# Recurrent layers of a four-layer cross-attention stack: GpSimd adds the four channel chunks of the first norm's inputs and squares, TensorE multiplies once per statistic, and the mean's place in TensorE's order moves

## The chip, the cores and the metric

One Trainium2 chip, one core of it. The metric is the device time of one execution in microseconds (us). Four engines do the arithmetic: TensorE (PE: matmuls; PEld is its weight load), VectorE (DVE), ScalarE (ACT) and GpSimd (POOL). SyncE (SP) issues the DMAs. Each engine runs its own instructions strictly in the order in which they are written and waits on counters (semaphores) that the other engines raise.

## The reference

Sixteen sequences of 100 tokens with 512 channels go through four layers. Layers 0 and 2 are attention layers. Layers 1 and 3, the recurrent ones, are where the change lies. Cut to what matters, one of them computes:

```
def _ln(x, w, b, eps=1e-05):
    m = x.mean(-1, keepdims=True)
    v = ((x - m) ** 2).mean(-1, keepdims=True)
    return (x - m) / jnp.sqrt(v + eps) * w + b
...
xa = _ln(x, ln1_w, ln1_b)
sx = jnp.concatenate([state[:, 1:2] - xa[:, :1], xa[:, :-1] - xa[:, 1:]], axis=1)
...
def step(s, rkvw):
    a = k_t[..., :, None] * v_t[..., None, :]
    out = jnp.einsum('bhi,bhij->bhj', r_t, u * a + s)
    s = a + w_t[..., :, None] * s
    return (s, out)
...
xc = _ln(x1, ln2_w, ln2_b)                     # the second norm
return x1 + sigmoid(xr2 @ Wfr.T) * (square(relu(xk2 @ Wfk.T)) @ Wfv.T)
```

The first `_ln` is the first norm, `step` the recurrence over the 100 tokens, the second `_ln` the second norm. Five mixes of `xa` and `sx` feed the projections in front of `step`; a norm per head, a gate, Wo and the residual lead from it to `x1`. The mean and the variance of the norm are taken over the 512 channels of each token.

## The kernel before

Channels lie on the 128 partitions, in four chunks (C = 4) of 128, so a tensor of one group is 128 x 4 x 200. A group is two sequences (N = 200 tokens); a layer has eight groups. The mean over the channels is a matmul with a 128 x 128 matrix whose entries are all 1/512 (`mean_w`): four matmuls, one per chunk, add up in PSUM (`pe_mean`, L235 to L238). The variance is four more over the squares (`pe_var`, L249 to L254). Between them DVE subtracts the mean (`dve_center`, L240 to L243), ACT squares (`act_square`, L245 to L247), and after the variance ACT takes Ln and Exp for the reciprocal root (L256 to L261) and DVE scales (L263 to L266).

The layer is a pipeline over turns, written out in `turns` (L435 to L447), and each engine has one body for a turn. Turn g treats three groups at once. Its `front` part does the first norm, the mixes and the first halves of the projections of group g+1. Its `rec` part runs the recurrence of group g. Its `back` part finishes the recurrence of group g-1 (head norm, gate, Wo, second norm), and its `tail` part does the feed-forward end of group g-2. There is one turn with the front alone (called the front-only turn below), then turn 0 (front and rec), turn 1 (front, rec, back), five loop turns 2 to 6 with all four parts (`Fori`, L443), and three turns that drain the pipe and have no front. So each layer has eight first norms, and the two layers have sixteen, ten of them in loop turns.

The order of work around the change is written by hand for each engine.

- DVE's turn is 16 steps, each a product (L670, k times v into PSUM) and a scan (L685, the recurrence). The products and scans are called product 0 to 15 and scan 0 to 15. Between step 0 and step 1 DVE copies a state column (L714) and centres the first norm (L717, which calls L243). The scaling of the first norm (L739, L266) comes between scan 2 and step 3, right behind the centring of the head norm (L737).
- POOL multiplies each scanned state with r (L1069, "r-product" 0 to 15 below), 128 x 800 elements each, and adds the token to the mixes (L1049). It holds an r-product back until DVE has finished the next product (L1059). The last r-product of a turn, number 15, waits for product 0 of the following turn (L1060 and L1061):

```
if n < 15:
    wait(pool, "kv", i, n + 2)
elif front:
    wait(pool, "kv", f, 1)
```

- PE sums pairs of r-products over the heads (`reduce`, L454 to L464, matmuls of L462). Reduce 6 and reduce 7 of a group fall into the next turn. All halves of the big projections go through `project_half` (L466 to L473, matmuls of L471), 8 matmuls each. The profile shows each fp32 matmul as two entries, so a half is x16, a statistic of four matmuls x8.
- At the top of a loop turn PE does, in this order: the mean of the first norm (L492), the first half of the feed-forward gate ("fr", L499), reduce 6 (L501), the second half of fr (L503), the first half of the feed-forward value ("fv", L506), the variance (L508), reduce 7 (L510), the second half of fv (L513), and the means of the head norm (`heads`, L520, matmuls of L478). In the turns 0 and 1 and in the front-only turn the mean is also the first thing.
- ACT takes the tanh of both halves of fr (L900), then squares the centred input (L906, L247), then does the norm's Ln and Exp.

Of the kernel before, what the change touches and what calls it, by code (L numbers as in the profile page):

```python
# [10 lines left out]
ALU = mybir.AluOpType  # L11
# [7 lines left out]
N = NB * L  # L19
# [12 lines left out]
class Signal:  # L32
# [4 lines left out]
    def __init__(self, sem, per):  # L37
        self.sem, self.per = sem, per
# [5 lines left out]
def ds(i, n):  # L44

    return bass.ds(i * n, n)
# [169 lines left out]
def norm_signals(core, name, per=2):  # L216

    return [core.new_signal(f"{name}_{n}", per) for n in ("mu", "cen", "sq", "var", "lnv", "rstd", "nrm")]
# [53 lines left out]
def project(pe, core, w, weight, src, k_chunks=C, m_chunks=range(C)):  # L272
# [20 lines left out]
    head_out=2, head_mean=1, head_centred=1, head_squares=1, head_var=1, head_log_var=1, head_rstd=1,  # L293
    head_normed=1, head_affine=4, gated=1, out_sum=2, x1=1,
    state0_in_xs2=1, xc=4, shift2=1, ffn_mix=8, ffn_k_sum=2, ffn_relu=2, ffn_squared=2, ffn_r_sum=2, ffn_tanh=2,
    ffn_v_sum=2, ffn_gated=2, group_done=1)

BACK = DM * 2

# [1 line left out]
class RwkvMemory:  # L301
# [4 lines left out]
    def __init__(self, core):  # L306
        r = Region(core.arena, core.own)
        start = r.at
        self.W = {}
        for n in ("r", "k", "v", "g"):  # L310
            self.W[n] = r.take(C, D)
        self.w1 = r.take(C, 5 * DM)
        self.w2 = r.take(D)
        self.low = r.take(D)
        self.td1 = r.take(C, DD)
        self.vec = r.take(17, C)
        middle = r.at
        self.s0 = r.take(C, 16, B)
        for n in ("o", "fr", "fk", "fv"):
            self.W[n] = r.take(C, D)  # L320
        self.start, q = start, C * D
        cuts = [start, start + q, start + 2 * q, start + 3 * q, start + 4 * q, middle]
        self.front_spans = list(zip(cuts[:-1], cuts[1:]))
        cuts = [middle + (r.at - middle) * n // 4 for n in range(5)]
        self.back_spans = list(zip(cuts[:-1], cuts[1:]))
        self.left_early = start + 4 * q + C * 5 * DM

        self.n1 = Norm(core, norm_signals(core, "rw1", 1), 0, 0, 7, 7).memory(r)
        self.xs = r.take(C, NB, E)
        self.sx, self.xx = r.take(C, N), r.take(C, N)  # L330
        self.tha, self.thl = r.take(N), r.take(N)
        self.xm = [r.take(C, N) for _ in range(5)]
        self.gt, self.rk, self.e1 = self.n1.s2, self.n1.yc, self.xm[1]

        self.r, self.g, self.bon = (r.take(C, N) for _ in range(3))
        self.k, self.v = (r.take(C, NB, E) for _ in range(2))
        self.we = r.take(2, 4, NB * E)
        self.spread = [r.take(2, 4, E) for _ in range(4)]
        self.kv = core.psum[:, 0:2, :].rearrange("p a b -> p (a b)")[:, 0:2 * 4 * E]

        self.ring = [r.take(4, NB * E) for _ in range(4)]
        self.n2 = Norm(core, norm_signals(core, "rw2", 1), 0, 0, 7, 7).memory(r, self.n1.rs)
        self.xs2 = r.take(C, NB, E)
        self.thr = r.take(C, N)

        self.xk2, self.ors, self.og2 = r.take(C, N), r.take(C, N), r.take(C, N)
        self.oc, self.osq = self.n2.yc, self.n2.s2
        self.sx2, self.xr2, self.ff, self.kk = self.ors, self.n2.yc, self.og2, self.n2.s2

        self.v_rows = core.dram["v_rows"]  # L350
        self.s = {n: core.new_signal("rw_" + n, per) for n, per in RWKV_SIGNALS.items()}


def rwkv(core, m, name, base, after):

    X, wide, dram, psum = core.X, core.wide, core.dram, core.psum
# [5 lines left out]
    def wait(eng, n, i, k=0):  # L362

        eng.wait_ge(m.s[n].sem, m.s[n].at(i, k))

    def sem(n):
        return m.s[n].sem

    def xg(g):

        return X[:, :, ds(g, N)]

    def seq(v):
        return v.rearrange("p c (b t) -> p c b t", b=NB)

    def pairs(v, cc):

        return v[:, 2 * cc:2 * cc + 2, :].rearrange("p c (b t) -> p (c b) t", b=NB)
# [13 lines left out]
    def chunk(b, j, a=0, z=P):  # L392

        return psum[a:z, b, j * N:(j + 1) * N]

    def item(n):

        cc, q, odd = n // 8, n % 8 // 2, n % 2
        return cc, q, 8 * odd + q, 2 * odd
# [35 lines left out]
    def turns(eng, body):  # L435

        core.wait_before(eng, after)
        wait(eng, "weights", occ + 1)
        body(base - 1, -1, front=True, rec=False, back=False, tail=False)
        wait(eng, "weights_back", occ + 1)  # L440
        body(base, 0, front=True, rec=True, back=False, tail=False)
        body(base + 1, 1, front=True, rec=True, back=True, tail=False)
        with eng.Fori(2, G - 1) as g:  # L443
            body(g + base, g, front=True, rec=True, back=True, tail=True)
        body(base + G - 1, G - 1, front=False, rec=True, back=True, tail=True)
        body(base + G, G, front=False, rec=False, back=True, tail=True)
        body(base + G + 1, G + 1, front=False, rec=False, back=False, tail=True)  # L447


    def tensor(pe):  # L450
        def body(i, g, front, rec, back, tail):
            f, b, t = i + 1, i - 1, i - 2

            def reduce(pair, j):  # L454

                wait(pe, "r_states", j, 2 * pair + 2)
                for n in (2 * pair, 2 * pair + 1):
                    cc, q, _, t0 = item(n)
                    rv = m.ring[n % 4].rearrange("p (h c) (b e) -> p h (c b) e", h=2, b=NB)
                    for h in range(2):  # L460
                        r0 = 32 * (t0 + h)
                        mm = pe.matmul(psum[r0:r0 + 32, 6, 0:2 * N], core.red_w[:, 24 - 8 * q:56 - 8 * q],  # L462
                                       rv[:, h, :, 0:L], start=q == 0, stop=q == 3)
                mm.then_inc(sem("r_states_sum"), 1)  # L464

            def project_half(n, src, h, bank, told):  # L466

                for j in range(2):
                    for k in range(C):
                        c = 2 * h + j  # L470
                        mm = pe.matmul(chunk(bank, j), m.W[n][:, k, c * P:(c + 1) * P], src[:, k, :], start=k == 0,  # L471
                                       stop=k == C - 1)
                mm.then_inc(sem(told), 1)  # L473
# [12 lines left out]
                                   start=True, stop=True)  # L486
                mm.then_inc(sem("mix_sum"), 1)

            if front:
                if tail:  # L490
                    pe.wait_ge(m.n2.lnv.sem, m.n2.lnv.at(t, 1))
                m.n1.pe_mean(pe, lambda c: X[:, c, ds(g + 1, N)], f)  # L492
            if tail:
                wait(pe, "ffn_mix", t, 8)
                if rec:
                    wait(pe, "mix_term", i, 20)
                elif back:
                    wait(pe, "bonus", b, 1)
                project_half("fr", m.xr2, 0, 4, "ffn_r_sum")  # L499
            if back:  # L500
                reduce(6, b)  # L501
            if tail:
# [1 line left out]

                wait(pe, "ffn_squared", t, 2)
                project_half("fv", m.kk, 0, 2, "ffn_v_sum")  # L506
            if front:
                m.n1.pe_var(pe, f)  # L508
            if back:
                reduce(7, b)  # L510

            if tail:
                project_half("fv", m.kk, 1, 3, "ffn_v_sum")  # L513
# [43 lines left out]
            if front:  # L557
# [5 lines left out]
                for k in range(C):  # L563
                    mm = pe.matmul(chunk(7, 1, BACK, BACK + DM), m.w1[:, k, P:P + DM], m.xx[:, k, :], start=k == 0,
                                   stop=k == C - 1)
# [55 lines left out]
            if front:  # L621
                wait(pe, "decay_hidden", f, 1)
                wait(pe, "mix_term", f, 16)
                for c in range(C):
                    mm = pe.matmul(chunk(4 + c // 2, c % 2), m.low[0:DD, c * P:(c + 1) * P], m.thl[0:DD, :], start=True,
                                   stop=True)
# [9 lines left out]
            if back:  # L636
# [6 lines left out]
                project_half("fk", m.xk2, 1, 3, "ffn_k_sum")  # L643

        turns(pe, body)


# [394 lines left out]

    def gpsimd(pool):
        def body(i, g, front, rec, back, tail):
            f = i + 1

            def add_token(x):
                wait(pool, "mix_term", f, 4 * x + 4)
                pool.tensor_tensor(seq(m.xm[x]), seq(m.xm[x]), m.xs[:, :, :, 1:E], ALU.add).then_inc(sem("mixed"), 1)  # L1049

            for n in range(16):
                if rec:
                    if n % 8 == 0:
                        wait(pool, "r", i, n // 8 + 1)
                    sv = m.ring[n % 4].rearrange("p (h c) (b e) -> p h (c b) e", h=2, b=NB)[:, :, :, 0:L]
                    rb = pairs(m.r, n // 8).unsqueeze(1).broadcast_to([P, 2, 2 * NB, L])
                    wait(pool, "states", i, n + 1)
# [4 lines that stand above are left out]
                if front and 8 <= n < 12:  # L1062
                    add_token(n - 8)
                if front and n == 13:
                    add_token(4)
                if rec:
                    if n == 13:
                        wait(pool, "kv", i, 16)
                    pool.tensor_tensor(sv, sv, rb, ALU.mult).then_inc(sem("r_states"), 1)  # L1069

        turns(pool, body)
# [1105 lines left out]
```

## Time and profile before

| what | value |
|---|---|
| median of three runs | 3159.27 us |
| the three runs | 3155.25 to 3165.43 us |
| the profiled execution, its own time | 3159.77 us |
| span of that execution in the trace | 3158.0 us |
| PE, DVE, ACT, POOL busy, share of the span | 91 %, 63 %, 43 %, 21 % |
| mean granted clock of PE | 0.956 of full speed |

The profile is one execution, recorded by the hardware profiler. All starts are microseconds from the start of the span. A row of the timeline gives start, length, engine, line of the kernel, operation, output and input with the shape, the number of instructions merged into the row, and in brackets the idle time before it and who ended it. The recurrent layers run from about 633 to 1310 us and from about 2439 us to the end.

### The profile page before, as it was taken

Reading aid. Unit: us, or ns where it says so; the run is one execution under the profiler, and the core shown is the slowest. Engines: PE = TensorE matmul, PEld = TensorE weight load, DVE = VectorE, ACT = ScalarE, POOL = GpSimd, SP = SyncE. Lnnn points to the kernel's source line nnn. Section 1 sums busy time; section 2 is a strip of 40 time slices with the busy share of each in tenths; the row PEclk is TensorE's granted clock in tenths of the full one; section 3 lists DMA queues with packets and bytes.
Section 4 is the critical chain, followed back from the end, with each engine's and each line's share of the span. In section 5 each row is a group of like instructions: output and inputs, shape, how many; then the busy total and the mean of one; then the engine's idle time right before and its main releaser. Section 6 shows DMA issues by size and latency. Waiting matters only on the chain.

```text
span 3158.0 us, 54224 instructions
## 1 busy us (share of the span) xinstructions
PE 2862.6 (91%) x18304; PEld 2232.6 (71%) x18304; DVE 1976.0 (63%) x4824; ACT 1365.7 (43%) x3457; POOL 664.9 (21%) x436
## 2 busy tenths in 40 slices
PE   7999998878999998689999998899988789999986
PEld 7555555866888887685455454899988668888866
DVE  2877877358999999334555555210100689999993
ACT  1888887533444443263444444321321234444432
POOL 0111110024444445100000000000000344444440
PEclk9999999988999999899999998899999889999998
DMA  2110100323333333100000000300001333333340
GB/s 104 36 34 22 34 32 3 126 65 97 91 90 89 89 89 100 59 27 20 20 28 19 19 28 1 147 0 0 0 0 78 88 90 90 89 89 90 91 118 22
DMA packets 96162, 182.78 MB, mean 58 GB/s; under 512 B 10122, under 2 KB 87498, under 8 KB 92462
## 3 DMA queue, kind: packets, MB, share of 16 engines
q1 hardware_dynamic: 96046, 181.27, 18.7%
q8 instruction: 68, 1.11, 0.1%
q14 instruction: 48, 0.39, 0.0%
HBM read 171.34 MB, written 9.90 MB: 57 GB/s over the span
## 4 chain that ended last, share of the span: by engine, by line
PE 66%; DVE 12%; issue 9%; ACT 8%; POOL 1%; DMA 1%; DVEq 0%; SPq 0%; ACTq 0%; POOLq 0%
PE psum L471 19%; PE psum L276 11%; PE psum L1820 6%; PE psum L1702 4%; PE psum L1265 3%; PE psum L462 3%; DVE psum L670 3%; ACT arena L1468 2%; ACT arena L2010 2%; PE psum L1757 2%; PE psum L1715 2%; PE psum L478 2%; PE psum L1277 2%; PE psum L252 2%; DVE arena L685 2%
## 5 line engine op out<-in xcount | busy, mean ns | idle before, releaser
L471 PE MATMUL psum<-arena 128*128 128x200 f32 x4096 | 773.2, 347 | 51.4 <-DVE arena L838 18.6
L471 PEld LDWEIGHTS psum<-arena 128*128 128x128 f32 x4096 | 723.4, 198 | 135.6 <-issue 79.3
L1069 POOL TENSOR_TENSOR arena<-arena 128x800 f32<-128x800 f32 x256 | 454.8, 1780 | 457.1 <-DVE psum L670 457.1
L685 DVE TENSOR_TENSOR_SCAN arena<-arena,psum 128x808 f32<-128x808 f32 x256 | 469.9, 1836 | 39.0 <-PE psum L462 23.8
L276 PE MATMUL psum<-arena 128*128 128x200 f32 (+1 forms) x2048 | 354.6, 336 | 14.7 <-POOLq L139 13.3
L276 PEld LDWEIGHTS psum<-arena 128*128 128x128 f32 x2048 | 351.6, 192 | 16.0 <-POOLq L139 13.3
L1468 ACT ACTIVATE arena<-arena 100x361 f32<-100x361 f32 x512 | 300.4, 590 | 87.5 <-DVE arena L1379 85.8
L1049 POOL TENSOR_TENSOR arena<-arena 128x800 f32<-128x800 f32 x80 | 140.5, 1756 | 868.3 <-DVE arena L693 692.1
L670 DVE TENSOR_TENSOR psum<-arena 128x808 f32<-128x808 f32 x256 | 280.1, 1094 | 5.8 <-DVE arena L685 0.5
L1379 DVE CUSTOM_DVE_ANT_0 arena<-psum,arena 100x361 f32<-100x361 f32 x512 | 254.1, 530 | 45.4 <-ACT arena L1468 37.9
L1265 PEld LDWEIGHTS psum<-arena 100*128 100x128 f32 x1536 | 146.3, 142 | 131.1 <-ACT arena L1480 60.3
L247 ACT ACTIVATE arena<-arena 128x800 f32<-128x800 f32 x56 | 48.7, 869 | 411.5 <-DVE arena L243 411.5
L1953 DVE SCALAR_TENSOR_TENSOR arena<-psum,arena 128x200 f32 (+1 forms) x32 | 11.4, 419 | 339.9 <-PE psum L276 339.9
L2010 ACT ACTIVATE arena<-arena 100x361 f32<-100x361 f32 x256 | 149.5, 586 | 147.0 <-DVE arena L1895 147.0
L1265 PE MATMUL psum<-arena 100*128 100x100 f32 x1536 | 189.5, 258 | 24.2 <-ACT arena L1480 23.9
L1757 PEld LDWEIGHTS psum<-arena 100*128 100x128 f32 x768 | 86.7, 145 | 166.0 <-issue 87.9
L1715 PE MATMUL psum<-arena 128*128 128x512 f32 (+1 forms) x384 | 189.4, 605 | 0.0
L1820 PE MATMUL psum<-arena 128*128 128x200 f32 x1024 | 176.6, 336 | 7.1 <-ACT arena L2032 7.1
L1702 PE MATMUL psum<-arena 128*128 128x361 f32 x512 | 180.2, 477 | 1.6 <-DVE arena L1851 1.5
L1820 PEld LDWEIGHTS psum<-arena 128*128 128x128 f32 x1024 | 175.9, 192 | 7.4 <-issue 7.4
L876 ACT ACTIVATE arena<-arena 128x8 f32 (+1 forms) x256 | 54.0, 212 | 267.7 <-DMA arena<-v_rows 266.5
L1757 PE MATMUL psum<-arena 100*128 100x100 f32 x768 | 117.0, 263 | 37.2 <-ACT arena L1999 23.0
(128 smaller groups left out, 4036.0 us busy)
## 6 DMA issues: line engine op xcount, KB each, us to landing
arena<-v_rows SPq DMA_DIRECT2D x512, 202.0 KB, 3.2
arena<-ctxT SPq DMA_DIRECT2D x32, 722.0 KB, 4.2
arena<-L_w SPq DMA_DIRECT2D x9, 1024.0 KB, 10.3
arena<-L_w SPq DMA_DIRECT2D x8, 1152.0 KB, 16.1
v_rows<-arena SPq DMA_DIRECT2D x32, 202.0 KB, 2.1
arena<-L_fc SPq DMA_DIRECT2D x4, 1024.0 KB, 7.8
arena<-L_pj SPq DMA_DIRECT2D x4, 1024.0 KB, 17.1
arena<-xT SPq DMA_DIRECT2D x4, 800.0 KB, 12.3
```

The costliest lines, as they stand in the source:

```text
L276: mm = pe.matmul(core.part(w, m), weight[:, k, m * P:(m + 1) * P], src(k), start=k == 0, stop=k == k_chunks - 1)
L471: mm = pe.matmul(chunk(bank, j), m.W[n][:, k, c * P:(c + 1) * P], src[:, k, :], start=k == 0, stop=k == C - 1)
L670: dve.tensor_tensor(m.kv.rearrange("p (h x) -> p h x", h=2), kb, m.spread[n % 4].rearrange("p h a e -> p h (a e)"), ALU.mult).then_inc(sem ...
L685: dve.tensor_tensor_scan(m.ring[n % 4].rearrange("p j e -> p (j e)"), m.we[:, cc].rearrange("p j e -> p (j e)"), m.kv, 0.0, ALU.mult, ALU. ...
L1069: pool.tensor_tensor(sv, sv, rb, ALU.mult).then_inc(sem("r_states"), 1)
L1265: mm = pe.transpose(bank[4 + 3 * (n % 2)][:, j * L:(j + 1) * L], pr[h % 8][0:L, j * P:(j + 1) * P], ident[0:L, 0:L])
L1379: dve.tensor_tensor_reduce(out=sm[n][0:L], in0=bank[n][0:L, 0:S], in1=nmask[u][0:L], scale=1.0, scalar=FLT, op0=ALU.add, op1=ALU.min, accu ...
L1468: act.activation(pr[k % 8][0:L, 0:S], sm[n][0:L], ACT.Exp, bias=nmx[0:L, k:k + 1], scale=-1.0, accum_out=den[0:L, k:k + 1]).then_inc(exp_r ...
L1702: mm = pe.matmul(bank[6 + c % 2][:, 0:S], Wk[:, k, c * P:(c + 1) * P], ctxt[u % 2][:, k, :], start=k == 0, stop=k == C - 1)
L1715: mm = pe.matmul(bank[6 + j % 2][0:n, :], ctxt[u % 2][:, k, a:a + n], Wv[:, k, :], start=k == 0, stop=k == C - 1)
L1757: mm = pe.transpose(bank[4][:, j * L:(j + 1) * L], pr[h % 8][0:L, j * P:(j + 1) * P], ident[0:L, 0:L])
L1820: mm = pe.matmul(part(2 + q % 2, m), fc[:, k, j * P:(j + 1) * P], norms[u].yc[:, k, :], start=k == 0, stop=k == C - 1)
```

## The change

GpSimd gets two folds per first norm, each of two additions. The first adds chunks 0 and 1 to chunks 2 and 3 (128 x 400) and then the two remaining chunks (128 x 200). The fold of the inputs stands at the start of POOL's turn and writes a new buffer `fold` by way of `n1.yc`. The fold of the squares stands ahead of r-product 2 and works in place. PE then multiplies once for the mean and once for the variance, and waits for the fold ahead of each. In loop turns the mean moves behind the first half of fr; the variance moves behind reduce 7 in all turns. A counter `folded` is added, four per group.

```
     ffn_v_sum=2, ffn_gated=2, group_done=1, folded=4)
...
         self.fold = r.take(N)
...
-            if front:
+            def front_mean():
+
                 if tail:
                     pe.wait_ge(m.n2.lnv.sem, m.n2.lnv.at(t, 1))
-                m.n1.pe_mean(pe, lambda c: X[:, c, ds(g + 1, N)], f)
+                wait(pe, "folded", f, 2)
+                pe.matmul(m.n1.mean_ps, core.mean_w, m.fold, start=True, stop=True).then_inc(m.n1.mu.sem, 1)
+
+            if front and not tail:
+                front_mean()
             if tail:
                 wait(pe, "ffn_mix", t, 8)
...
                 project_half("fr", m.xr2, 0, 4, "ffn_r_sum")
+                if front:
+                    front_mean()
             if back:
                 reduce(6, b)
...
-            if front:
-                m.n1.pe_var(pe, f)
             if back:
                 reduce(7, b)
+            if front:
+                wait(pe, "folded", f, 4)
+                pe.matmul(m.n1.var_ps, core.mean_w, m.n1.s2[:, 0], start=True, stop=True).then_inc(m.n1.var.sem, 1)
...
     def gpsimd(pool):
         def body(i, g, front, rec, back, tail):
-            f = i + 1
+            f, b = i + 1, i - 1
...
+            def fold(a, k, out):
+                pool.tensor_tensor(a[:, 0:2], k[:, 0:2], k[:, 2:4], ALU.add).then_inc(sem("folded"), 1)
+                wait(pool, "folded", f, 1 if out is m.fold else 3)
+                pool.tensor_tensor(out, a[:, 0], a[:, 1], ALU.add).then_inc(sem("folded"), 1)
+
+            if front:
+                if rec and back:
+                    wait(pool, "bonus_sum", b, 1)
+                pool.wait_ge(m.n1.mu.sem, m.n1.mu.at(f))
+                fold(m.n1.yc, xg(g + 1), m.fold)
             for n in range(16):
+                if front and n == 2:
+                    pool.wait_ge(m.n1.sq.sem, m.n1.sq.at(f, 1))
+                    fold(m.n1.s2, m.n1.s2, m.n1.s2[:, 0])
                 if rec:
                     if n % 8 == 0:
                         wait(pool, "r", i, n // 8 + 1)
```

## Rows read from the trace of the kernel before

**Rows 1.** The page: busy time of the engines, and the group of DVE's scans.
```profile
PE 2862.6 (91%) x18304; PEld 2232.6 (71%) x18304; DVE 1976.0 (63%) x4824; ACT 1365.7 (43%) x3457; POOL 664.9 (21%) x436
...
L685 DVE TENSOR_TENSOR_SCAN arena<-arena,psum 128x808 f32<-128x808 f32 x256 | 469.9, 1836 | 39.0 <-PE psum L462 23.8
```

**Rows 2.** Busy time by engine in one loop turn, with granted clock, DMA share and GB/s.
```profile
985.60:1064.00 78.40, 77.01 (x450) 66.34 (x449) 73.20 (x90) 32.39 (x68) 37.17 (x21) 0.98 0.32 90
```

**Rows 3.** Waits of PE and DVE in one loop turn: total us, times, longest.
```profile
PE psum L471 <- POOL arena L1049: 1.2, 1, 1.2
...
DVE arena L685 <- PE psum L462: 2.1, 1, 2.1
```

**Rows 4.** Timeline of PE at the top of the loop turn at 978 us.
```profile
977.71 1.52 PE L237 MATMUL psum<-arena 128*128 x8
979.07 2.87 PE L471 MATMUL psum<-arena 128*128 128x200 f32 x16
981.87 0.88 PE L462 MATMUL psum<-arena 128*32 128x400 f32 x8
...
988.19 1.52 PE L252 MATMUL psum<-arena 128*128 128x200 f32 x8
...
993.26 1.52 PE L478 MATMUL psum<-arena 128*128 128x200 f32 x8
```

**Rows 5.** Timeline of DVE, POOL and ACT at the top of the same turn.
```profile
981.07 2.48 DVE L670 TENSOR_TENSOR psum<-arena 128x808 f32<-128x808 f32 x1
...
983.63 1.74 POOL L1069 TENSOR_TENSOR arena<-arena 128x800 f32<-128x800 f32 x1 [0.94 <-DVE psum L670]
...
985.60 0.98 DVE L243 TENSOR_TENSOR arena<-arena,psum 128x800 f32<-128x800 f32 x1
...
986.49 1.00 DVE L670 TENSOR_TENSOR psum<-arena 128x808 f32<-128x808 f32 x1
986.61 0.87 ACT L247 ACTIVATE arena<-arena 128x800 f32<-128x800 f32 x1 [0.31 <-DVE arena L243]
...
987.57 1.75 POOL L1069 TENSOR_TENSOR arena<-arena 128x800 f32<-128x800 f32 x1 [2.20 <-DVE psum L670]
...
994.88 0.99 DVE L737 TENSOR_TENSOR arena<-arena,psum 128x800 f32<-128x800 f32 x1 [0.78 <-PE psum L478]
```

**Rows 6.** Timeline of POOL in layer 0: smaller additions and products of two tensors.
```profile
98.23 1.18 POOL L1533 TENSOR_TENSOR arena<-arena 100x256 f32<-100x256 f32 x2 [2.75 <-DVE arena L1404]
...
302.40 1.67 POOL L1518 TENSOR_TENSOR arena<-arena 128x400 f32<-128x400 f32 x2 [22.99 <-PE psum L1277]
```

**Rows 7.** Timeline of PE behind long idle times, turns 0 and 1 of layer 1.
```profile
685.13 3.04 PE L252 MATMUL psum<-arena 128*128 128x200 f32 x8 [5.20 <-ACT arena L247]
687.96 4.08 PE L471 MATMUL psum<-arena 128*128 128x200 f32 x16
...
752.75 3.04 PE L252 MATMUL psum<-arena 128*128 128x200 f32 x8 [4.78 <-ACT arena L247]
...
760.81 3.50 PE L471 MATMUL psum<-arena 128*128 128x200 f32 x16
```

**Rows 8.** The copies ahead of the centring: count by form (ten in loop turns).
```profile
L714 DVE COPY arena<-arena x16: 148/150/176, 633.0 to 2951.6; 128x8 f32 x10, 128x8 f32<-128x8 f32 x6
```

**Rows 9.** Timeline of POOL and DVE in turn 0 of layer 1.
```profile
679.93 2.42 POOL L1049 TENSOR_TENSOR arena<-arena 128x800 f32<-128x800 f32 x1 [7.43 <-DVE arena L693]
...
682.60 0.98 DVE L243 TENSOR_TENSOR arena<-arena,psum 128x800 f32<-128x800 f32 x1
...
690.35 0.99 DVE L266 TENSOR_TENSOR arena<-arena 128x800 f32<-128x800 f32 x1 [0.99 <-ACT arena L261]
```

**Rows 10.** Timeline of POOL and DVE in turn 1 of layer 1.
```profile
749.06 1.73 POOL L1069 TENSOR_TENSOR arena<-arena 128x800 f32<-128x800 f32 x1 [1.01 <-DVE psum L670]
...
761.12 0.99 DVE L737 TENSOR_TENSOR arena<-arena,psum 128x800 f32<-128x800 f32 x1 [1.46 <-PE psum L478]
```

**Rows 11.** Timeline of PE in the front-only turn of layer 1.
```profile
632.91 3.03 PE L237 MATMUL psum<-arena 128*128 128x200 f32 x8 [8.78 <-ACT arena L1509]
```

More of the change, by code:

```diff
@@ L295 @@
     state0_in_xs2=1, xc=4, shift2=1, ffn_mix=8, ffn_k_sum=2, ffn_relu=2, ffn_squared=2, ffn_r_sum=2, ffn_tanh=2,
-    ffn_v_sum=2, ffn_gated=2, group_done=1)
+    ffn_v_sum=2, ffn_gated=2, group_done=1, folded=4)
 BACK = DM * 2
@@ L348, in __init__ @@
         self.sx2, self.xr2, self.ff, self.kk = self.ors, self.n2.yc, self.og2, self.n2.s2
+        self.fold = r.take(N)
         self.v_rows = core.dram["v_rows"]
```

## The prediction

> **What bounds the kernel now.** I read the page's busy times first, then the busy times of single loop turns, then the waits of one turn, and last the timeline at the top of a turn, where every edit lies. PE is busy for 91 % of the span [rows 1], so a PE multiplication saved looks like time saved. One loop turn agrees at first: of 78.4 us PE is busy 77.0 and DVE 73.2 [rows 2]. But two waits show that the turn is a ring and not one engine's queue [rows 3]: once a turn PE waits 1.2 us for POOL's mix addition, and DVE waits 2.1 us for a reduce. Around the ring the bound passes from PE to DVE and back. What counts is therefore where the new wait sits on that ring.
>
> At the top of a turn PE runs far ahead of DVE. It starts the mean at 977.71 and goes on to fr at 979.07 [rows 4], while DVE centres with that mean only at 985.60 [rows 5]. So the mean is ready some 6.5 us before DVE wants it, and PE spends the lead on work for other groups.
>
> **Removed.** Each statistic loses three of four matmuls. Four matmuls hold PE for 979.07 - 977.71 = 1.36 us for the mean and 1.45 us for the variance [rows 4], so three are 1.0 us each and 2.0 us per norm. Over sixteen norms that is 32 us at most.
>
> **Added on POOL.** Two additions of 128 x 400 cost 1.67 us, or 0.84 each, and two of 128 x 256 cost 1.18, or 0.59 each [rows 6]. From the slope between them, 0.25 us for 144 elements, a 128 x 200 addition is an estimated 0.49 us. With 0.05 us between the halves for the semaphore, a fold is 1.38 us. POOL has room for two (37 us busy of 78 [rows 2]); its position is what matters.
>
> **The fold of the inputs, in a loop turn.** It stands first in POOL's turn, so behind r-product 15 of the turn before, and that one waits for product 0 of this turn. Product 0 ends at 983.55, r-product 15 runs from 983.63 to 985.37 [rows 5]. The fold then ends at 985.45 + 1.38 = 986.83, and PE can multiply at about 986.9. With the mean gone from the top, PE begins the first half of fr at 977.71 and finishes it after 2.80 us (979.07 to 981.87 [rows 4]), at 980.5. It must then wait **6.4 us** for the fold, with nothing else allowed to pass: reduce 6, the second half of fr, fv, reduce 7 and the head means all queue behind it. Even a fold that cost nothing would be ready only at 985.5, so 5 us of stall would remain against 2 us saved.
>
> DVE's centring moves from 985.60 to about 987.6; r-product 0 follows product 1 and moves with it (987.57 now [rows 5]).
>
> **Behind the stall.** Rows of PE after idle times of 5 us show half rate: the eight entries at 685.13 took 3.04 us where the same work takes 1.52 [rows 7, 4], and the half projection at 687.96 took 4.08 us instead of 2.87, so at 0.17 us more for each slow entry seven of sixteen were still slow, and full rate came back near 690.2, 5.1 us after the restart. That is 1.2 GHz instead of 2.4. In turn 1 the slow stretch lasted from 752.75 to about 761.8, since the row at 760.81 is 0.6 us over its 2.87 [rows 7, 4]. I take 5.1 us, the shorter and nearer case, which costs 2.55 us of PE work; the bounds are 0 and 4.5 us (half of 9.0).
>
> The Trainium skill ("TensorE: Matmul & The Clock Gate", Part 1) says of this that "the ramp penalty is <1% of a typical kernel span" and is not to be fitted. By that the term would be left out and the sum below would be about 26 us lower. The rows put it close to that 1 %, but it recurs in every turn, so I keep it.
>
> **The fold of the squares.** ACT squares in 0.87 us [rows 5], behind both tanh of fr, and the second of these now waits for a half of fr that has itself moved behind the stall. Then POOL must add before r-product 2. I estimate the sum ready at 995.2 to 996.5. PE reaches the variance after reduce 6, fr and fv (981.87 to 988.19, 6.32 us [rows 4]) and reduce 7 (0.81), that is at 986.9 + 0.33 + 6.32 + 0.81 + 2.55 = 996.9, so this second wait costs about nothing. Its cover is the slow clock: without that PE would arrive at 994.4 and wait 1 us or so. R-product 2 waits for product 3, which comes later still, so the recurrence does not feel the fold.
>
> **Sum of a loop turn.** From the mean to the end of the head means PE needs 0.33 + 6.32 + 0.81 + 0.33 + 2.8 + 1.5 = 12.1 us at full rate, with 2.55 for the slow clock 14.7, so it ends at 1001.6. Now it ends at 993.26 + 1.52 = 994.8 [rows 4]. The shift is **6.8 us**. DVE waits 0.78 us for those head means already now (994.88 [rows 5]), so it moves by nearly as much, the scaling of the norm with it, and both engines go on in their old relation to the end of the turn: nothing there has slack to give back on this ring. Ten loop turns [rows 8] make 68 us.
>
> **The other turns.** Turn 1: r-product 15 ends at 750.79 [rows 10], the fold at 752.2, the mean's matmul at half rate at 753.0, the centring at 754.0. Product 1, scan 1 and product 2 (1.00 + 1.84 + 1.00) end at 757.9, r-product 1 at 759.7, the squares' fold at 761.1, the variance at 761.9, and the head means, slow, at 764.7. DVE begins behind them at 761.12 now [rows 10], so +3.6 us, twice 7.2. Turn 0: POOL is free at 682.35, the fold ends at 683.75, centring starts at 684.6 instead of 682.60 [rows 9]. By the same steps the squares' fold ends at 692.6 and the variance at 693.4, where it ends at 688.17 now [rows 7]. PE's next projection and the scaling (690.35 now [rows 9]) both hang on it, so +5.2 us, twice 10.4. Front-only: the mean took 3.03 us at half rate [rows 11] and becomes fold plus one matmul, 1.4 + 0.1 + 0.7, a gain of 0.8; the squares give back 0.3. That is -0.5, twice -1.
>
> No DMA is moved. The new counter is one more increment at the start, on POOL, under the loads of layer 0: nothing. The additions could hold up DVE operations with two inputs in SBUF: product 0 takes 2.48 us instead of 1.00 when it meets an r-product [rows 5]. But while the folds run DVE is in a scan or waits, by the times above, so I take 0, with 1.4 us per fold as the upper bound.
>
> **Total:** 68 + 7.2 + 10.4 - 1 = +84.6 us on the profiled execution's 3159.77, which lies 0.5 us over the median: some 3244 us. Lower end: no clock loss (-2.55 per loop turn, 25 us) and folds of the inputs at no cost (-1.4, 14 us), +45 us or 3205. Upper end: 4.5 us of clock loss per loop turn (+20) and collisions in half of the norms (+12), with a few us for the steps that I left at nothing: +120 us or 3280.
>
> **Rivals.**
>
> 1. *The sums are in before PE asks; the change saves its matmuls.* Then sixteen norms give 32 us back: 3128 us. For it: POOL is busy for less than half a turn [rows 2], and the mean was moved back by a half projection. Against: the fold cannot start before product 0 is done, and that ends 3 us after PE arrives. It decides from the point at which PE reaches the mean 3.3 us or more after product 0's end (r-product 15 and fold); now it arrives 3.0 us before it. Chance 0.07.
>
> 2. *PE's stall is absorbed and only DVE's later centring costs.* If the turn is really DVE's chain, it pays 2.0 us in ten loop turns and about 2 in the four turns 0 and 1: +28, 3188 us. For it: DVE is busy 73.2 of 78.4 us and PE waits once on its side [rows 2, 3]. Against: DVE itself waits for PE's head means right behind the stall. Chance 0.10.
>
> 3. *The additions collide with DVE.* With the blocked product as the pattern, 2.48 - 1.00 = 1.5 us for about one fold in each of sixteen norms comes on top: +24, 3271 us. For it: the row itself. Against: DVE's work beside the folds is scans, which run at 1.84 us on average beside r-products [rows 1]. The Trainium skill ("SBUF — State Buffer", Who interferes with whom) has the same rule: a DVE operation with two SBUF inputs contends with GpSimd's reads, and whoever starts first holds the pair for the whole instruction. The trace agrees on the 2.48 us. Chance 0.07.
>
> **How the numbers follow.** My forecast, the stall with or without the full clock loss, has 0.76. The range 3205 to 3280 holds it and rival 3, 0.83 together; it leaves out rivals 1 and 2. A measurement of this kernel tells about 0.3 % (9 us) from no change. Faster by more than that: 0.07. Within it: 0.03, a share of rival 2 in which the 2 us saved per norm pay for the centring. Slower: 0.90.
>
> **What would show it.** In the changed profile PE's wait for POOL's addition ahead of the single matmul of the mean should be about 6 us in ten turns, and PE's granted clock in the loop turns should fall below the 0.98 of now [rows 2]. Loop turns should be near 85 us. DVE's wait for the head means should stay under 2 us, and the variance's matmul should wait little. If PE's wait there is under 2 us, the order on POOL was not what I read, and rival 1 holds; if it is 6 us and the turn is still 80 us, rival 2.

## The result, and the profile after

| | us |
|---|---|
| before, median (3155.25 to 3167.61) | 3162.35 |
| after, median of four (3289.7 to 3299.28) | 3296.07 |
| ratio after / before, 95 % interval | 1.0426 [1.0405, 1.0447] |
| forecast, and its range | 3244 (3205 to 3280) |

The change makes the kernel slower, as forecast, but by 134 us instead of 85, and the time lies outside the range.

The page of the changed kernel first: the busy times, and the group of DVE's scans (line, engine, operation; busy time and mean in ns; idle time ahead of it and who ended it).

```profile
PE 2857.9 (87%) x18112; PEld 2215.9 (67%) x18112; DVE 1986.2 (60%) x4824; ACT 1362.7 (41%) x3457; POOL 715.9 (22%) x500
...
L694 DVE TENSOR_TENSOR_SCAN arena<-arena,psum 128x808 f32<-128x808 f32 x256 | 470.0, 1836 | 106.4 <-PE psum L463 93.6
```

PE has 192 entries fewer than in [rows 1], and is busy for only 4.7 us less, because many of the remaining entries run at half rate (the mean granted clock is 0.934, 0.956 before). The scans take as long as before, but DVE now idles 106 us ahead of them instead of 39, and 94 us of that end with a reduce on PE (L463, L462 before). A wait of this kind stands in [rows 3], 2.1 us in a turn; the prediction reads it there and lets none grow.

One loop turn of the changed kernel: busy time by engine, granted clock, DMA share and GB/s; and the waits of PE and DVE in that turn (total, times, longest).

```profile
1030.50:1118.50 88.00, 76.31 (x438) 64.33 (x437) 74.58 (x90) 32.03 (x68) 40.33 (x25) 0.95 0.28 80
```

```profile
PE psum L495 <- POOL arena L1063: 7.7, 1, 7.7
PE psum L519 <- POOL arena L1063: 2.6, 1, 2.6
...
DVE arena L694 <- PE psum L463: 12.9, 3, 6.2
DVE arena L739 <- PE psum L472: 3.1, 1, 3.1
```

The turn has grown from 78.4 us [rows 2] to 88.0; three of the ten loop turns take 89.6 to 90.0. PE waits 7.7 us for the sum of the inputs (L495 is the mean's matmul, L1063 the fold's second addition) and 2.6 us for the sum of the squares (L519 is the variance's). DVE waits 6.2 us ahead of one scan.

The timeline at the top of a loop turn of the changed kernel, PE, then DVE, POOL and ACT, shows which scan it is. These rows answer to [rows 4, 5].

```profile
1026.08 1.04 PE L495 MATMUL psum<-arena 128*128 128x200 f32 x2 [7.68 <-POOL arena L1063]
1027.05 1.56 PE L463 MATMUL psum<-arena 128*32 128x400 f32 x8
1028.54 7.10 PE L472 MATMUL psum<-arena 128*128 128x200 f32 x32
1035.57 0.88 PE L463 MATMUL psum<-arena 128*32 128x400 f32 x8
1039.01 0.60 PE L519 MATMUL psum<-arena 128*128 128x200 f32 x2 [2.56 <-POOL arena L1063]
...
1042.16 1.52 PE L479 MATMUL psum<-arena 128*128 128x200 f32 x8
```

```profile
1020.08 2.47 DVE L679 TENSOR_TENSOR psum<-arena 128x808 f32<-128x808 f32 x1
...
1022.63 1.73 POOL L1091 TENSOR_TENSOR arena<-arena 128x800 f32<-128x800 f32 x1 [0.94 <-DVE psum L679]
1024.32 1.03 POOL L1061 TENSOR_TENSOR arena<-arena 128x400 f32 x1
1025.42 0.61 POOL L1063 TENSOR_TENSOR arena<-arena 128x200 f32<-128x200 f32 x1
...
1028.78 1.84 DVE L694 TENSOR_TENSOR_SCAN arena<-arena,psum 128x808 f32<-128x808 f32 x1 [6.23 <-PE psum L463]
1030.53 0.15 DVE L723 COPY arena<-arena 128x8 f32 x1
1030.59 0.98 DVE L243 TENSOR_TENSOR arena<-arena,psum 128x800 f32<-128x800 f32 x1
```

Follow it from product 0, which ends at 1022.55. POOL does r-product 15 and then the fold, as forecast, and PE multiplies at 1026.08. Only then does PE reach reduce 6 (1027.05), at half rate, and only behind reduce 6 does DVE start scan 0 (1028.78). Scan 0 waits for reduce 6 because it overwrites the ring buffer that reduce 6 reads: in DVE's `scan`, `wait(dve, "r_states_sum", b, n // 2 + 7)` for n < 4. The centring stands behind scan 0 on DVE, so it starts at 1030.59, 8.0 us after product 0's end. In the kernel before it started 2.05 us after it [rows 5]. Everything that hangs on the centring is late: the square, product 1, r-products 0 and 1, the fold of the squares behind them, and so the variance.

In the three longer loop turns the projection behind the variance runs slowly too, some 4 us where it takes 2.87 in the other seven:

```profile
1126.97 1.00 PE L519 MATMUL psum<-arena 128*128 128x200 f32 x2 [2.17 <-POOL arena L1063]
1127.77 4.20 PE L472 MATMUL psum<-arena 128*128 128x200 f32 x16
```

### The profile page after: what moved, and what is told of

Same layout as the page of the kernel before. It is cut to its first block, busy times and chain, and to the rows that moved or that the text cites. A ratio compares the mean times of both kernels' runs of the same rounds, so it can differ in the third digit from the quotient of the medians.

```text
span 3297.5 us, 53929 instructions
## 1 busy us (share of the span) xinstructions
PE 2857.9 (87%) x18112; PEld 2215.9 (67%) x18112; DVE 1986.2 (60%) x4824; ACT 1362.7 (41%) x3457; POOL 715.9 (22%) x500
## 3 DMA queue, kind: packets, MB, share of 16 engines
q1 hardware_dynamic: 96046, 181.27, 17.8%
## 4 chain that ended last, share of the span: by engine, by line
PE 49%; DVE 14%; issue 10%; ACT 5%; POOL 4%; DMA 1%; DVEq 1%; ACTq 0%; POOLq 0%; SPq 0%
PE psum L472 15%; PE psum L276 9%; PE psum L1842 5%; PE psum L1724 4%; DVE psum L679 3%; DVE arena L694 3%; PE psum L463 3%; ACT arena L2032 2%; PE psum L1779 2%; PE psum L1737 2%; PE psum L479 2%; DVE arena L702 2%; PE psum L486 2%; POOL arena L1058 1%; POOL arena L1061 1%
## 5 line engine op out<-in xcount | busy, mean ns | idle before, releaser
L472 PE MATMUL psum<-arena 128*128 128x200 f32 x4096 | 789.7, 353 | 51.5 <-DVE arena L847 18.6
L472 PEld LDWEIGHTS psum<-arena 128*128 128x128 f32 x4096 | 742.3, 202 | 136.1 <-issue 78.8
L276 PEld LDWEIGHTS psum<-arena 128*128 128x128 f32 x2048 | 351.0, 192 | 16.0 <-POOLq L139 13.3
L679 DVE TENSOR_TENSOR psum<-arena 128x808 f32<-128x808 f32 x256 | 280.8, 1097 | 5.8 <-DVE arena L694 0.5
L1287 PE MATMUL psum<-arena 100*128 100x100 f32 x1536 | 189.5, 258 | 24.2 <-ACT arena L1502 24.0
L1842 PE MATMUL psum<-arena 128*128 128x200 f32 x1024 | 176.3, 335 | 7.1 <-ACT arena L2054 7.1
L1842 PEld LDWEIGHTS psum<-arena 128*128 128x128 f32 x1024 | 175.6, 192 | 7.4 <-issue 7.4
L1061 POOL TENSOR_TENSOR arena<-arena 128x400 f32<-128x400 f32 (+1 forms) x32 | 32.9, 1027 | 618.1 <-DMA arena<-L_w 527.3
```

The costliest lines, as they stand in the source:

```text
L276: mm = pe.matmul(core.part(w, m), weight[:, k, m * P:(m + 1) * P], src(k), start=k == 0, stop=k == k_chunks - 1)
L679: dve.tensor_tensor(m.kv.rearrange("p (h x) -> p h x", h=2), kb, m.spread[n % 4].rearrange("p h a e -> p h (a e)"), ALU.mult).then_inc(sem ...
L1287: mm = pe.transpose(bank[4 + 3 * (n % 2)][:, j * L:(j + 1) * L], pr[h % 8][0:L, j * P:(j + 1) * P], ident[0:L, 0:L])
L1842: mm = pe.matmul(part(2 + q % 2, m), fc[:, k, j * P:(j + 1) * P], norms[u].yc[:, k, :], start=k == 0, stop=k == C - 1)
```

## The experiments

Theory A: the ring runs through reduce 6. PE's wait for the inputs' sum holds reduce 6, reduce 6 holds scan 0, and DVE and PE stand still together. Rival B: PE alone pays; what exceeds the forecast comes from additions longer than estimated and from the squares' wait, and DVE's wait is a bystander. Rivals C and D are named where they are put to the test. The kernel before took 3160.09 us (median of seven) beside e1 to e4, 3161.47 (median of 23) beside e5 to e7 and 3163.06 (median of seven) beside e8. The kernels of e1, e2 and e3 were executed once each; where a kernel was executed more often, its times lie within 13 us of one another.

**The inputs alone (e1).** The squares go back to four matmuls, and POOL's fold of them goes.

```
+            if front:
+                m.n1.pe_var(pe, f)
             if back:
                 reduce(7, b)
-            if front:
-                wait(pe, "folded", f, 4)
-                pe.matmul(m.n1.var_ps, core.mean_w, m.n1.s2[:, 0], start=True, stop=True).then_inc(m.n1.var.sem, 1)
...
-                if front and n == 2:
-                    pool.wait_ge(m.n1.sq.sem, m.n1.sq.at(f, 1))
-                    fold(m.n1.s2, m.n1.s2, m.n1.s2[:, 0])
```

> The fold of the inputs alone: the squares are again multiplied chunk by chunk, at their old place ahead of reduce 7. Theory A (the ring runs through reduce 6: the mean's wait holds reduce 6 back, scan 0 waits for reduce 6, and so DVE stands still while PE does): the mean's wait of 7.7 us and DVE's wait of 6.2 us stay, only the squares' wait of 2.6 us goes and three matmuls (1.0 us) come back, so about -1.6 us in ten loop turns and -4 us in each of the four turns 0 and 1: 3296 - 33 = 3263 us. Rival B (PE alone pays, what exceeds the forecast comes from the longer additions and the squares' wait, and DVE's wait is a bystander): the squares are about a third of the 134 us, some 3250 us or less.

Measured: 3255.78 us. The time lies between the two expectations and tells little. The waits of PE and DVE through layer 1 tell more (the last line is the kernel before):

```profile
PE psum L495 <- POOL arena L1061: 54.4, 7, 12.6
...
DVE arena L692 <- PE psum L463: 44.2, 13, 6.3
...
DVE arena L685 <- PE psum L462: 10.3, 7, 2.1
```

The mean's wait (54.5 us in the whole change over the same stretch) and DVE's wait for reduces (45.5) are both nearly unchanged without any fold of squares. So what DVE waits longer for reduces than before belongs to the inputs' fold.

**The squares alone (e2).** The kernel before, whose mean stays four matmuls at the top of the turn, with the fold of the squares and the variance as in the change.

```
-            if front:
-                m.n1.pe_var(pe, f)
             if back:
                 reduce(7, b)
+            if front:
+                wait(pe, "folded", f, 2)
+                pe.matmul(m.n1.var_ps, core.mean_w, m.n1.s2[:, 0], start=True, stop=True).then_inc(m.n1.var.sem, 1)
...
             for n in range(16):
+                if front and n == 2:
+                    pool.wait_ge(m.n1.sq.sem, m.n1.sq.at(f, 1))
+                    fold(m.n1.s2, m.n1.s2, m.n1.s2[:, 0])
```

> The fold of the squares alone: the mean is again four matmuls at the top of the turn, with no wait. Both theories: no stall ahead of reduce 6. Theory A: the squares' fold still stands behind r-product 1, ready at about 994 us on the clock of the old turn at 978 us, while PE wants it at 989.0, so a stall of 5 us takes the place of 2.6 and slows PE's clock behind it: +6.3 us in ten loop turns, some +10 us in the other turns, 3236 us. Rival C (the squares' side is cheap, as the forecast had it, since PE comes late to it): 3170 us.

Measured: 3235.50 us, as theory A had it; rival C falls. Two rows of PE in a loop turn, the variance's matmul and the projection behind it:

```profile
1015.99 1.03 PE L512 MATMUL psum<-arena 128*128 128x200 f32 x2 [5.67 <-POOL arena L1056]
1016.82 5.43 PE L472 MATMUL psum<-arena 128*128 128x200 f32 x16
```

PE waits 5.67 us for the squares' sum and runs the whole next projection at half rate (5.43 us; 2.87 at full rate [rows 4]). Each fold alone costs 75 us or more; together they cost 134 and not 171, since the stall for the one covers part of the other: PE waits 5.67 us for the squares here and 2.56 in the change.

**Reduce 6 ahead of the mean (e3).** The whole change with two neighbours on PE exchanged, in loop turns and in turn 1 (turn 0 and the front-only turn have no reduce 6).

```
-            if front and not tail:
-                front_mean()
...
-                if front:
-                    front_mean()
             if back:
                 reduce(6, b)
+            if front:
+                front_mean()
```

> The whole change, with reduce 6 moved ahead of the mean's wait on PE (0.8 us of work). Theory A: scan 0 no longer waits, DVE's centring comes some 4 us earlier against PE, and a loop turn falls from 88 us to about 84.5; turn 1 gains 5 us: 3296 - 45 = 3251 us, with DVE's wait of 6.2 us ahead of scan 0 gone. Rival B (PE alone pays): only the 0.8 us of reduce 6 move out from behind the wait, in twelve turns, 3286 us.

Measured: 3258.77 us. Moving 0.9 us of work out from behind the wait gives back 37 us, where rival B allows 10. At the top of a loop turn:

```profile
1014.33 1.74 POOL L1089 TENSOR_TENSOR arena<-arena 128x800 f32<-128x800 f32 x1 [0.95 <-DVE psum L677]
1014.49 1.84 DVE L692 TENSOR_TENSOR_SCAN arena<-arena,psum 128x808 f32<-128x808 f32 x1 [0.24 <-DVE psum L677]
...
1016.25 0.84 DVE L721 COPY arena<-arena 128x8 f32 x1
...
1017.79 1.03 PE L495 MATMUL psum<-arena 128*128 128x200 f32 x2 [5.17 <-POOL arena L1061]
...
1018.97 0.99 DVE L243 TENSOR_TENSOR arena<-arena,psum 128x800 f32<-128x800 f32 x1 [1.89 <-PE psum L495]
...
1027.41 0.61 PE L517 MATMUL psum<-arena 128*128 128x200 f32 x2 [0.23 <-POOL arena L1061]
...
1030.57 1.52 PE L479 MATMUL psum<-arena 128*128 128x200 f32 x8
...
1100.88 0.83 DVE L721 COPY arena<-arena 128x8 f32 x1
```

Scan 0 starts right behind product 0, the wait of 6.2 us is gone, the centring waits 1.9 us for the mean, and the variance waits 0.23 us. From product 0's end (1014.25) to the end of the head means (1032.09) it is 17.8 us; the forecast had 1001.6 - 983.55 = 18.1. The turn lasts 1100.88 - 1016.25 = 84.6 us. That is the length of the loop turn that was forecast, to 0.6 us; the change has reduce 6 on the wrong side of the wait. So close a match is in part luck: e3 does reduce 6's 0.8 us before the wait, where the forecast has it behind, and a longer fold, a longer slow stretch and the variance's wait of 0.23 us make up for that.

**No additions (e4).** Neither fold, no wait for one; the matmuls of the change in their new places, on chunk 0 alone: the kernel leaves the other three chunks out of both statistics.

```
-                wait(pe, "folded", f, 2)
-                pe.matmul(m.n1.mean_ps, core.mean_w, m.fold, start=True, stop=True).then_inc(m.n1.mu.sem, 1)
+                pe.matmul(m.n1.mean_ps, core.mean_w, X[:, 0, ds(g + 1, N)], start=True, stop=True).then_inc(m.n1.mu.sem, 1)
...
-                wait(pe, "folded", f, 4)
+                pe.wait_ge(m.n1.sq.sem, m.n1.sq.at(f, 1))
```

> No addition on POOL and no wait for one: one matmul per statistic, on chunk 0 alone, in the places that the change gives them (the mean and the variance leave out the other three chunks). It prices what the change removes. If the 2.0 us of PE per norm lie on the path: 3127 us. Theory A expects less, since DVE, with about 1.4 us of waits for PE per turn in that stretch, becomes the bound: -1.4 us in ten loop turns, -9 us in the other turns, 3139 us. If the other engines hide all of it: 3159 us.

3139.86 us, ratio 0.9936 [0.9919, 0.9953]. The matmuls that the change removes are worth 20 us and not 32. Loop turns last 76.8 to 77.1 us. PE's waits over four of them, beyond the one for the mix addition:

```profile
PE psum L463 <- POOL arena L1082: 2.6, 2, 1.3
PE psum L472 <- DVE arena L738: 1.4, 5, 0.3
```

That is 4.0 us, where the kernel before has 0.5. PE waits for the chain of DVE and POOL before all of the 2.0 us per norm are gained.

**Inputs folded a turn ahead (e5).**

```
+                pool.tensor_tensor(m.fold, x[:, 0], x[:, 1], ALU.add).then_inc(sem("folded"), 1)
+                for c in (2, 3):
+                    wait(pool, "folded", j, c - 1)
+                    pool.tensor_tensor(m.fold, m.fold, x[:, c], ALU.add).then_inc(sem("folded"), 1)
...
+                if front and ahead and n == 2:
+                    fold(f + 1, xg(g + 2))
```

> The kernel before, with the inputs of the next group folded a whole turn ahead: three in-place additions of 128 x 200 stand between r-products 1 and 2, where POOL is idle for 5 us, and the mean is one matmul at the top of the following turn. The squares stay with PE. Theory A (what cost was the place of the additions on POOL, not the additions): no new wait, half of what the run without additions gained, 3150 us. Rival D (additions on POOL cost by themselves, through DVE's shared reads or POOL's order): 3165 us or more.

3156.51 us, the median of eleven, ratio 0.9991 [0.9982, 1.0]. For the inputs the additions' place was the trouble: rival D falls. But the 10 us hoped for are not there either. Rows of this kernel, reduce 6 at the top of one loop turn and the additions in the next:

```profile
906.93 0.88 PE L463 MATMUL psum<-arena 128*32 128x400 f32 x8 [1.29 <-POOL arena L1082]
...
995.95 0.61 POOL L1051 TENSOR_TENSOR arena<-arena 128x200 f32 x1
996.74 0.61 POOL L1054 TENSOR_TENSOR arena<-arena 128x200 f32<-128x200 f32 x1 [0.19 <-POOL arena L1051]
997.53 0.61 POOL L1054 TENSOR_TENSOR arena<-arena 128x200 f32<-128x200 f32 x1 [0.18 <-POOL arena L1054]
```

```profile
PE psum L463 <- POOL arena L1082: 2.5, 2, 1.3
```

The second fence is PE's waits over four loop turns. The saved 1.0 us takes PE to reduce 6 before r-product 13 is done, and in two of the four turns PE now waits for it, 1.2 and 1.3 us. In layer 1 turn 0 also lasts 72.2 us instead of 68.2; PE's clock there is lower, as the busy times of the stretch from 720 to 740 us show, of before and then of this kernel (the column ahead of the last two is the granted clock):

```profile
720.00:740.00 20.00, 18.74 (x105) 15.15 (x106) 15.26 (x20) 4.61 (x14) 12.06 (x7) 0.97 0.34 93
```

```profile
720.00:740.00 20.00, 18.75 (x88) 15.13 (x81) 13.59 (x20) 2.88 (x10) 11.52 (x7) 0.80 0.20 60
```

In layer 3 turn 0 has a low clock in both kernels, and it is this kernel's that is shorter (before first):

```profile
2486.30:2558.20 71.90, 55.53 (x280) 45.05 (x280) 60.89 (x68) 18.27 (x49) 36.12 (x21) 0.83 0.38 107
```

```profile
2488.20:2558.60 70.40, 53.49 (x274) 42.94 (x274) 61.28 (x69) 18.16 (x49) 37.54 (x23) 0.82 0.37 103
```

So turn 0 changes by 4 us within the kernel before too, and its lengthening in layer 1 is not shown to come from the edit. Why PE gets the lower clock was not tried.

**Squares early (e7), and both (e6).** In e7 one figure of e2 is changed; e6 adds the same place for the squares to e5.

```
-                if front and n == 2:
+                if front and n == 0:
                     pool.wait_ge(m.n1.sq.sem, m.n1.sq.at(f, 1))
                     fold(m.n1.s2, m.n1.s2, m.n1.s2[:, 0])
```

> The fold of the squares alone as in the run of that name, but ahead of r-product 0 instead of ahead of r-product 2. Theory A (the 75 us of that run are the place behind r-product 1): PE's wait falls from 5.7 us to about 1, no slow clock follows, 3158 to 3168 us. Rival D (the additions themselves, or the later place of the variance): still 3220 us or more.

> The run before, and also the squares folded on POOL, but ahead of r-product 0, with the variance as one matmul behind reduce 7. The sum is ready some 1.8 us behind the square, PE would wait about 1 us for it, and r-product 0 is pushed into product 2 on DVE, which then starts late by 1.5 us (the pattern of product 0). Theory A: the matmuls saved and the collision about cancel, 3150 to 3162 us. Rival D (the additions cost by themselves): 3180 us or more.

e7: 3165.96 us, 1.0017 [1.0007, 1.0026]. The place behind two r-products on POOL makes nearly all of the 75 us of e2: with the fold ahead of them PE's wait for the squares over four loop turns is 4.0 us, 1.0 each. e6: 3169.89 us, 1.0027 [1.0015, 1.0039], some 8 us over what theory A allowed it, but 10 us short of rival D's 3180. PE's wait for the squares over four loop turns, of e7 and then of e6, and in e6 its wait for r-product 13 and DVE's product 2 in a loop turn:

```profile
PE psum L512 <- POOL arena L1056: 4.0, 4, 1.0
...
PE psum L513 <- POOL arena L1068: 4.0, 4, 1.0
PE psum L463 <- POOL arena L1089: 5.1, 4, 1.3
...
996.34 2.37 DVE L673 TENSOR_TENSOR psum<-arena 128x808 f32<-128x808 f32 x1
```

With both folds placed early and all 96 matmuls gone the kernel is still not faster than before. Per loop turn PE waits 1.0 us for the squares and 1.3 us for r-product 13, and product 2 takes 2.37 us instead of 1.01, since r-product 0 now runs beside it: the collision that this run was expected to have. Loop turns take 78.1 to 78.5 us, about as long as before (77.5 to 78.4). What the kernel loses lies in the front-only turn and turn 0, together 124.5 us in either layer (117.7 and 120.9 before); why was not tried.

**PE kept busy through its waits (e8).**

```
+                if tail:
+                    for _ in range(18):
+                        pe.matmul(m.n1.mean_ps, core.mean_w, X[:, 0, ds(g + 1, N)], start=True, stop=True)
                 wait(pe, "folded", f, 2)
...
+                if tail:
+                    pe.wait_ge(m.n1.sq.sem, m.n1.sq.at(f, 1))
+                    for _ in range(10):
+                        pe.matmul(m.n1.var_ps, core.mean_w, X[:, 0, ds(g + 1, N)], start=True, stop=True)
                 wait(pe, "folded", f, 4)
```

> The whole change, and in the ten loop turns PE fills its two waits with matmuls whose results are overwritten: 18 (6.0 us at full rate) ahead of the wait for the inputs' sum, 10 (3.3 us) between the square and the wait for the squares' sum. They end before the sums are there and only keep PE from standing idle. It prices the slow clock behind the stalls. Theory A (the ring runs PE's mean, reduce 6, scan 0, centring, squares, variance): the mean and reduce 6 run at half rate now and lie on the ring, 1.2 us, and the work behind the variance gains a little; the rest of the slow stretch is hidden in the squares' wait, which grows from 2.6 to about 4 us: -1.5 us per loop turn, 3281 us. My forecast's term (2.55 us of slow clock per loop turn, all of it on the path): 3270 us.

3279.75 us, ratio to before 1.0371 [1.0354, 1.0389]. The busy times of a loop turn, and PE's rows from the fillers (L496) to the projections behind reduce 6:

```profile
1030.00:1116.50 86.50, 83.05 (x492) 71.69 (x491) 74.09 (x89) 31.73 (x68) 39.95 (x26) 1.00 0.30 81
```

```profile
1103.26 6.25 PE L496 MATMUL psum<-arena 128*128 x36
1111.11 0.61 PE L498 MATMUL psum<-arena 128*128 128x200 f32 x2 [1.60 <-POOL arena L1070]
1111.65 0.88 PE L463 MATMUL psum<-arena 128*32 128x400 f32 x8
1112.46 5.68 PE L472 MATMUL psum<-arena 128*128 128x200 f32 x32
```

The clock stays full, reduce 6 and the projections run at their old speed, and the kernel gains 16 us, 1.6 per loop turn on average: loop turns take 86.9 to 87.2 us, so those of 88.0 gain 1.0 and the three of 89.6 to 90.0 some 2.8. So of the change's 134 us the slow clock behind the stalls of the loop turns is 16. The rest is the stalls with all that they hold up, and turns 0 and 1, whose clock e8 leaves alone, less the matmuls saved.

## Why the prediction was right and wrong

- **That the change is slower, and why PE stalls:** right. The fold stands behind r-product 15, that behind product 0, and PE arrives first. Forecast 6.4 us of stall in a loop turn, measured 7.7. How far the sum fell short can be read from the two profiled executions, which lie 139.5 us apart: the ten loop turns took 104 us more, where 68 were forecast, and the turns ahead of them 34 us in the two layers, where 16.6 were.
- **Rivals 1 and 2** fell. PE's stall is there, and turns grew by it. **Rival 3**, collisions with DVE: the products are as long as before (1097 ns on average in the changed kernel's page, 1094 before), so none to speak of, as taken. Its 3271 us should read 3268 (3244 + 24). Such a collision shows in e6 and e7, at product 2. The section of the Trainium skill that the prediction cites there ("SBUF — State Buffer", Who interferes with whom) also names copies among the operations of DVE that can take the shared pair. The copy ahead of the centring agrees, with 0.84 us in e3 where it falls beside the fold, 0.15 before [rows 8]; there it costs nothing, as the centring waits for the mean anyway.
- **The step that failed:** "DVE's centring moves from 985.60 to about 987.6". It moved by 6 us, from 2.05 us behind product 0's end to 8.0. The paragraph ahead of it named what queues behind PE's wait, reduce 6 first, and did not ask who waits for reduce 6. Scan 0 does, and the centring is behind scan 0. So DVE did not run ahead to the centring during the stall. e3 shows it: with reduce 6 ahead of the wait, the ten loop turns take 67.5 us more than before, where 68 were forecast, and the whole kernel 3259. Of the 37 us between e3 and the change rival B's count gives some 10 to reduce 6's own work, done during the wait; the rest is the price of the step. The upper end of the range had room for the clock and for collisions, and none for a longer path.
- **What followed from it:** "this second wait costs about nothing". With the centring late, the squares' sum is late too, and PE waits 2.56 us for it in the change; in e3, where the centring is within 0.7 us of the forecast's place behind product 0, 0.23.
- **The fold's cost**, 1.38 us, was too short: 128 x 400 took 1.03 us instead of 0.84 and 128 x 200 took 0.61 instead of 0.49, and from its start at 1024.32 to the matmul at 1026.08 it is 1.76 us. Both rows that the price was taken from [rows 6] are products with spread operands, not additions of two full ones, and the smaller has 100 partitions and not 128. No row showed the 0.05 us between the halves; here it is 0.07.
- **The slow clock:** 2.55 us per loop turn forecast, 1.6 on the path on average (e8). It occurs as the rows said, but part of it hides in the squares' wait, and in three of ten turns that wait brings a second slow stretch. The Trainium skill's sentence that the penalty is under 1 % of a span ("TensorE: Matmul & The Clock Gate", Part 1) agrees for the loop turns: 16 us are 0.5 % of 3296. Leaving the term out, as the prediction read that sentence, would have put the forecast further off.
- **The front-only turn and turns 0 and 1:** forecast +8 us per layer. Measured from the layer's first copy to the end of product 0 of turn 2, they grew by 18 us in layer 1 (195.2 to 213.3) and 16 in layer 3. The step that failed stands in turn 1 too, where scan 0 waits 6.25 us for reduce 6. Turn 0 has no reduce 6, and grew from 68.2 to 77.0 us at a granted clock of 0.77 (0.87 before). Even e3 has +15 and +13, so some 6 us per layer were mis-sized for other reasons. How much of that is clock and how much the longer additions was not separated.
- **The gain of the matmuls**, "32 us at most", is 20 (e4).

## What to carry to other kernels

A wait in an in-order queue is paid by everything behind it, and by everyone who waits for that. List what stands behind the new wait on its engine, and for each item look up its reader on the other engines; the nearest reader decides, not the one that the change is about. Work moved to an idle engine takes the place in that engine's order into the bargain: the same additions, with the matmuls that they save, cost 75 us behind two products and 5 us ahead of them.

## What the runs showed of the hardware that was not expected

An fp32 addition of two full operands on POOL takes 0.61 us at 128 x 200 and 1.03 at 128 x 400, so by these two sizes an estimated 2.1 ns for each further element of a partition and 0.2 us fixed; a product with a spread column at 128 x 400 takes 0.84 [rows 6]. Nor was it expected that the same turn would run at different clocks: late in turn 0 of layer 1 PE has 0.80 in e5 where the kernel before has 0.97, and turn 0 of the kernel before itself takes 68.2 us in layer 1 and, at a clock of 0.83, 71.9 in layer 3. And in the change PE dropped to half rate behind the squares' wait in the three loop turns where it was 2.2 to 2.4 us long, and not in the seven where it was 2.6 to 3.1, so the length of that wait alone does not decide.
